# Attention scores on TensorE: the weighing moved ahead of the fourth score tile, PSUM banks split four and two, both outer products on VectorE

## What was changed

`RING` becomes 2 banks for `ps_a` and 4 for `ps_b`. `weigh` for the key tile before is issued behind the third score tile of a key tile instead of behind the fourth, and so is the small work on `ps_m` that stood at the end of a key tile. The projection of keys and values goes from steps 1, 2 and 3 of the first half, two contraction halves in each, to steps 6 to 11, one in each; maxima are spread accordingly (four a step there, two in the other steps of the first half, three in the second half). Maxima, output rows, channels and projection come at other steps. GpSimd splits the keys behind the maxima of the second half, and issues the stores of the keys itself, part by part, instead of SyncE; SyncE loads the keys behind the negated maxima. In the RWKV layer VectorE computes both outer products, where GpSimd had the second. Lines that only follow from this (the startup's banks, a split of `load_stack` into queries and keys) are left out.

```diff
--- before.py
+++ after.py
@@ -69,8 +69,8 @@
 NT = HK * TILES + 1
 STEPA = 3 * NT
 PICKW = (TILES - 1) * P % L + P
-RING = 3
-assert STEPA % RING == 0 and UNITS % RING == 0 and 0 < QC - TILES * P <= TAIL
+RING_A, RING_B = 2, 4
+assert UNITS % RING_B == 0 and 0 < QC - TILES * P <= TAIL
 
 
 VEC = ["ln1_w", "ln1_b", "ln2_w", "ln2_b", "maa_x", "st0", "st1", "st2", "st3", "st4", "decay", "u",
@@ -329,9 +329,6 @@
                     pool.sem_inc(S["turn"], 1)
                     for c in range(CH):
                         nc.gpsimd.tensor_copy(aa[:, c, :, :, 0], state[:, c]).then_inc(S["state_set"], 1)
-                    if s is not None:
-                        pool.wait_ge(S["xh2_ready"], s * 4 + 4)
-                    outer(pool, nc.gpsimd, f, 1)
 
             over_groups(pool, turn)
             pool.wait_ge(early.scanned, SCANS)
@@ -776,6 +773,7 @@
             def turn(e, f, s, m):
                 if s is not None:
                     outer(dve, nc.vector, s, 0)
+                    outer(dve, nc.vector, s, 1)
                 if f is not None:
                     mix(f, 0, front_a, (S["r_done"], f * 2))
                     mix(f, 1, front_b, (S["g_done"], f * 2))
...
@@ -909,44 +907,40 @@
         KST01_SET, V1_SET = 6, 10
         V_TILES = [list(range(8)), list(range(8, NS))]
 
-        KV_STEPS, V_STEPS = (1, 2, 3), (9, 10)
-        MAX_STEP, ROWS_STEP, CHANNELS_STEP, PROJECT_STEP = 4, 5, 7, 8
+        KV_STEPS, V_STEPS = (6, 7, 8, 9, 10, 11), (9, 10)
+        MAX_STEP, ROWS_STEP, CHANNELS_STEP, PROJECT_STEP = (5, 4), 1, 3, 4
 
 
         UNIT_HEADS = (0, 2, 1, 3)
 
-        TAIL_STEPS = (5, 8, 11)
+        TAIL_STEPS = ((0, 2, 5), (5, 8, 11))
 
         def maxima_behind(j, s):
 
-            if j == 0 and s in KV_STEPS:
-                return (0, 1, 3)
-            if j == 0 and s % 4:
-                return (0, 3)
+            if j == 0:
+                return (0, 1, 2, 3) if s in KV_STEPS else (0, 1)
             return (0, 1, 3) if s % 2 else (0, 1, 2)
 
         def plan_of_maxima(j):
 
             todo = [[(2 * p + a, t, chunk) for a in range(2) for t in range(TILES) for chunk in range(3)] for p in range(2)]
-            sides = [1 - UNIT_HEADS[k] // 2 for s in range(NS) for k in maxima_behind(j, s)]
-            kv_sides = [1] * (len(todo[1]) - sides.count(1)) + [0] * (len(todo[0]) - sides.count(0))
-            assert len(sides) + len(kv_sides) == STEPA - 3 and len(kv_sides) == (CH * len(KV_STEPS) if j == 0 else 0)
             plan, until = [], []
             for s in range(NS):
-                plan += [todo[1 - UNIT_HEADS[k] // 2].pop(0) for k in maxima_behind(j, s)]
-                if s in TAIL_STEPS:
-                    plan.append((None, TILES, TAIL_STEPS.index(s)))
-                if j == 0 and s in KV_STEPS:
-                    plan += [todo[kv_sides.pop(0)].pop(0) for _ in range(CH)]
+                for k in range(HK):
+                    if k in maxima_behind(j, s):
+                        plan.append(todo[1 - UNIT_HEADS[k] // 2].pop(0))
+                    if k == WEIGH_BEHIND and s in TAIL_STEPS[j]:
+                        plan.append((None, TILES, TAIL_STEPS[j].index(s)))
                 until.append(len(plan))
             return plan, until
 
+        WEIGH_BEHIND = 2
         PLAN_A, UNTIL_A = zip(*[plan_of_maxima(j) for j in range(2)])
         assert all(len(plan) == STEPA for plan in PLAN_A)
 
         def step_after(j, s):
 
-            return UNTIL_A[j][s] + 1
+            return UNTIL_A[j][s]
 
         block = ctx.enter_context(nc.Block())
 
...
@@ -1072,16 +1066,16 @@
                 load_negmax(2 * b + 1, par, 1)
                 need(S["x3_ready"], b)
                 sp.dma_start(x2b[:, :], x2_dram[b]).then_inc(S["x2_in"], 16)
-                if not is_at(b, B - 1, B - 2):
-                    need(S["kparts_ready"], b + 3)
-                    store_keys(b + 2)
-                    need(S["b_done"], 2 * UNITS * b + UNITS)
-                    load_stack(b + 2, par, 0)
                 if not is_at(b, 0):
                     need(S["y_ready"], b)
                     sp.dma_start(out[b - 1], y_out[:, :]).then_inc(S["out_done"], 16)
+                if not is_at(b, B - 1, B - 2):
+                    need(S["b_done"], 2 * UNITS * b + UNITS)
+                    load_queries(b + 2, par, 0)
                 if not is_at(b, B - 1):
                     load_negmax(2 * b + 2, 1 - par, 0)
+                if not is_at(b, B - 1, B - 2):
+                    load_keys(b + 2, par, 0)
                 if not is_at(b, B - 1, B - 2):
                     need(S["mparts_ready"], b + 3)
                     store_mask(b + 2)
@@ -1112,9 +1106,26 @@
             for i in range(2):
                 nc.gpsimd.memset(mask3[i][:, :, :], 0.0).then_inc(S["pool_set"], 1)
 
+            def store_keys(b, *which):
+
+                for blk, part in enumerate(K_PART):
+                    if part in which:
+                        pool.dma_start(k_blocks[b, :, blk], kp[:, part, :]).then_inc(S["k_out"], 16)
+
             def k_parts(b, par):
+                src, rest = kvt[par][0:KV * HEAD, :], kr[:, :]
                 pool.wait_ge(S["kv_act"], 3 * b + 3)
-                parts(pool, nc.gpsimd, kp, kvt[par][0:KV * HEAD, :], kr[:, :], "kparts", b + 1)
+                nc.gpsimd.tensor_copy(kp[:, 0, :], src).then_inc(S["kparts_high"], 1)
+                pool.wait_ge(S["kparts_high"], b + 1)
+                nc.gpsimd.tensor_tensor(rest, src, kp[:, 0, :], ALU.subtract).then_inc(S["kparts_rest"], 1)
+                store_keys(b, 0)
+                pool.wait_ge(S["kparts_rest"], b + 1)
+                nc.gpsimd.tensor_copy(kp[:, 1, :], rest).then_inc(S["kparts_mid"], 1)
+                pool.wait_ge(S["kparts_mid"], b + 1)
+                nc.gpsimd.tensor_tensor(kp[:, 2, :], rest, kp[:, 1, :], ALU.subtract).then_inc(S["kparts_ready"], 1)
+                store_keys(b, 1)
+                pool.wait_ge(S["kparts_ready"], b + 1)
+                store_keys(b, 2)
 
             def mask_parts(b):
                 pool.wait_ge(S["mask_in"], 16 * b + 16)
...
@@ -1148,18 +1161,18 @@
 
             def body(b, par):
                 max_parts(2 * b + 1)
+                if not is_at(b, 0):
+                    rsqrt(b - 1)
+                    normalise(b - 1)
                 if not is_at(b, B - 1, B - 2):
-                    keys_stored(b + 1)
                     pool.wait_ge(S["kv_done"], 3 * b + 9)
                     if not is_at(b, B - 3):
                         load_ctx(pool, b + 3)
-                    k_parts(b + 2, par)
-
-                if not is_at(b, 0):
-                    rsqrt(b - 1)
-                    normalise(b - 1)
                 if not is_at(b, B - 1):
                     max_parts(2 * b + 2)
+                if not is_at(b, B - 1, B - 2):
+                    keys_stored(b + 1)
+                    k_parts(b + 2, par)
                 if not is_at(b, B - 1, B - 2):
                     mask_parts(b + 2)
                     pool.wait_ge(S["mparts_ready"], b + 3)
@@ -1222,9 +1235,9 @@
 
                 u, t, chunk = PLAN_A[j][step]
                 s0, n = CHUNKS[chunk]
-                dst = ps_a[:, step % RING, 0:n]
-
-                wait(pe, S["max_done"], m * STEPA + step - RING + 1)
+                dst = ps_a[:, (j * STEPA + step) % RING_A, 0:n]
+
+                wait(pe, S["max_done"], m * STEPA + step - RING_A + 1)
                 if t == TILES:
                     if chunk == 0:
                         pe.wait_ge(S[f"kst_in{i}"], tails)
@@ -1282,10 +1295,10 @@
 
                 unit, u = HK * s + k, UNIT_HEADS[k]
                 side = slice(u // 2 * HALF_P, u // 2 * HALF_P + KROWS)
-                dst = ps_b[:, unit % RING, :]
+                dst = ps_b[:, unit % RING_B, :]
                 keys = slice(s * P, s * P + P)
 
-                wait(pe, S["exp_done"], UNITS * n + unit - RING + 1)
+                wait(pe, S["exp_done"], UNITS * n + unit - RING_B + 1)
                 mm = nc.tensor.matmul(dst[:, 0:QC], kst[i][side, u % 2, keys], qst[i][side, u % 2, :],
                                  start=True, stop=not masked, skip_group_check=True)
                 keys = slice(s * P, s * P + (P if s < NS - 1 else LAST))
...
@@ -1354,38 +1367,42 @@
                         scores_a(ahead, step, n + 2, j, (b + par) * (STACK // 2) + STACK, masked, 1 - par)
                     step += 1
 
+                first = j == 0 and is_at(b, 0)
                 for s in range(NS):
                     for k in range(HK):
                         scores_b(i, par, n, s, k, masked)
                         if k in maxima_behind(j, s):
                             step_a()
-                        if s == 0 and k == 1 and not (j == 0 and is_at(b, 0)):
-                            weigh(n - 1, par if j else 1 - par, 1 - j, NS - 1)
-                    if s in TAIL_STEPS:
-                        step_a()
-                    if s >= 1:
```

(86 more changed lines are left out.)

## The program it belongs to

```python
# layer 0, for each token
a = k_t[:, :, :, None] * v_t[:, :, None, :]                    # outer product
out = jnp.einsum('bhk,bhkd->bhd', r_t, u * a + s)
s = a + w_t[:, :, :, None] * s
...
# layer 1
q = hidden_state @ Wq + bq
k = encoder_hidden_state @ Wk + bk
v = encoder_hidden_state @ Wv + bv
...
scores = jnp.einsum('bkgld,bksd->bkgls', q, k) * scale + mask
attn = jax.nn.softmax(scores, axis=-1)
out = jnp.einsum('bkgls,bksd->bkgld', attn, v)
...
x = layernorm(out @ Wo + bo + hidden_state) * gamma + beta
```

## Baseline

| | before |
|---|---|
| time, median of 3 runs | 2835.65 us (2827.94 to 2846.97) |
| profiled execution: its own time / its span | 2845.25 us / 2843.4 us |
| mean granted TensorE clock | 0.92 |
| TensorE busy, whole span | 2309.0 us (81%) |
| VectorE busy | 2123.1 us (75%) |
| ScalarE busy | 1648.0 us (58%) |
| GpSimd busy | 991.7 us (35%) |
| TensorE busy from 2200 to 2700 us | 441.34 of 500 us |
| ScalarE busy from 2200 to 2700 us | 356.16 of 500 us |
| VectorE busy from 2200 to 2700 us | 387.37 of 500 us |
| VectorE busy from 300 to 500 us (RWKV) | 177.04 of 200 us |

### Profiler output for the unedited kernel

How to read it: one execution, slowest core, us unless ns; L and a number is a source line. 1 busy time by engine, 2 the same in 40 slices (tenths; PEclk the granted TensorE clock), 3 DMA queues, 4 the chain that set the end, 5 groups by cost and what they waited for, 6 DMA issues and landing times.

```text
span 2843.4 us, 46126 instructions
## 1 busy us (share of the span) xinstructions
PE 2309.0 (81%) x15361; PEld 760.1 (27%) x15361; DVE 2123.1 (75%) x3450; ACT 1648.0 (58%) x3843; POOL 991.7 (35%) x940
## 2 busy tenths in 40 slices
PE   5677777755398888888888888888888888888887
PEld 2333334333122222222222222222222222222221
DVE  2888898884587777777777777777777777777760
ACT  3233323321037777677777767777777677777774
POOL 2522332320524333343443333434333343443301
PEclk8788888876579999999999999999999999999995
DMA  6355565443533333333333333333333333333200
GB/s 209 96 105 113 100 100 115 66 69 54 125 129 103 112 97 105 103 118 96 112 107 112 96 107 108 109 103 110 113 100 104 103 119 95 113 105 114 67 25 5
DMA packets 171285, 287.12 MB, mean 101 GB/s; under 512 B 83477, under 2 KB 110087, under 8 KB 168871
## 3 DMA queue, kind: packets, MB, share of 16 engines
q1 hardware_dynamic: 152224, 195.57, 28.3%
q0 software_dynamic: 12800, 65.81, 7.1%
q10 hardware_dynamic: 6022, 22.78, 2.5%
HBM read 200.03 MB, written 84.07 MB: 100 GB/s over the span
## 4 chain that ended last, share of the span: by engine, by line
PE 53%; ACT 13%; issue 4%; DVE 3%; DMA 0%; ACTq 0%; SPq 0%; POOL 0%; POOLq 0%; DVEq 0%
PE ps_o L1303 21%; PE ps_b L1289 15%; ACT probs L1484 13%; PE ps_m L1206 6%; PE ps_a L1241 4%; DVE mx L1521 2%; PE ps_a L1234 2%; PE ps_m L1261 1%; PE ps_m L1273 1%; PE ps_m L1217 1%; PE ps_m L1268 1%; PE ps_m L1253 0%; DVE kst L1505 0%; DMA k_blocks<-kp 0%; DVE kp L978 0%
## 5 line engine op out<-in xcount | busy, mean ns | idle before, releaser
L1521 DVE TENSOR_REDUCE mx<-ps_a 128x1 f32<-128x482 f32 (+1 forms) x2496 | 1511.8, 652 | 452.0 <-PE ps_a L1241 443.2
L1484 ACT ACTIVATE probs<-ps_b 128x400 f32<-128x400 f32 (+1 forms) x3072 | 1305.4, 510 | 302.4 <-PE ps_b L1289 299.5
L1289 PE MATMUL ps_b<-qst,kst 51*128 51x400 bf16 x3072 | 783.4, 339 | 231.3 <-ACT probs L1484 212.1
L1241 PE MATMUL ps_a<-kst,qst 48*128 48x482 bf16 (+1 forms) x2304 | 718.9, 377 | 20.7 <-DMA kst<-k_blocks 13.6
L1303 PE MATMUL ps_o<-probs,v 128*9 128x400 f32 x6144 | 669.7, 509 | 0.0
L1289 PEld LDWEIGHTS ps_b<-qst,kst 51*128 51x128 bf16 x3072 | 219.1, 94 | 883.8 <-ACT probs L1484 779.9
L1241 PEld LDWEIGHTS ps_a<-kst,qst 48*128 48x128 bf16 x2304 | 177.5, 94 | 213.1 <-DVE mx L1521 162.6
L301 POOL TENSOR_TENSOR x<-x,xn 128x400 f32<-128x400 f32 x80 | 94.3, 1206 | 293.0 <-DVE x L711 293.0
L1206 PE MATMUL ps_m<-ctx_t,wkv 128*128 128x482 f32 x360 | 194.1, 621 | 0.0
L978 POOL CAST max<-rowmax 128x13 bf16<-128x13 f32 x64 | 12.7, 198 | 511.1 <-DVE rowmax L1528 511.1
L1428 ACT ACTIVATE kvt<-ps_m,bkv 128x482 f32<-128x482 f32 (+1 forms) x90 | 59.6, 662 | 216.6 <-PE ps_m L1206 216.6
(11 more groups left out here) (166 smaller groups left out, 2317.2 us busy)
## 6 DMA issues: line engine op xcount, KB each, us to landing
ctx_t<-in_ctx_t POOLq DMA_DIRECT2D x32, 1444.0 KB, 8.0
k_blocks<-kp SPq DMA_DIRECT2D x192, 180.5 KB
kst<-k_blocks SPq DMA_DIRECT2D x128, 270.8 KB
mask<-mp_dram SPq DMA_DIRECT2D x96, 287.7 KB
mp_dram<-mp SPq DMA_DIRECT2D x32, 846.1 KB
vb<-v_dram SPq DMA_DIRECT2D x128, 200.0 KB, 4.5
ctx_t<-in_mask ACTq DMA_DIRECT2D x25, 722.0 KB, 6.1
mask<-in_mask POOLq DMA_DIRECT2D x32, 564.1 KB, 4.9
```

The lines of the kernel that those rows point to most:

```text
L1241: mm = nc.tensor.matmul(dst, qst[i][rows, u % 2, t * P:(t + 1) * P], kst[i][rows, u % 2, s0:s0 + n], start=True, stop=not masked, skip_gro ...
L1289: mm = nc.tensor.matmul(dst[:, 0:QC], kst[i][side, u % 2, keys], qst[i][side, u % 2, :], start=True, stop=not masked, skip_group_check=True)
L1484: nc.scalar.activation(probs[s % 2][0:rows, u, :], ps_b[0:rows, (HK * s + k) % RING, 0:QC], ACT.Exp)\
L1521: nc.vector.tensor_reduce(mx[j][:, tile, chunk:chunk + 1], ps_a[:, step % RING, 0:n], AX, ALU.max)\
```

## Timing with the edit

Run time went up by 4.2%.

The changed kernel took 2957.47 us (median of 4 runs, 2954.44 to 2969.05) against 2841.2 us for the kernel before beside it (2827.94 to 2846.97): the ratio is 1.0424, 95% interval 1.0372 to 1.0475. It is slower by about 4%, where 2755 us was forecast. The profiled execution has a span of 2952.6 us.

A forecast was written before the change was run, and what follows sets the result against it. The prediction took TensorE, 88% busy, to bound the kernel in attention. It summed 2836 - 141 (waits for exponentials) + 40 (two banks) + 20 (RWKV products) = 2755 us, with a range of 2690 to 2838.

The forecast's parts named there:

- The charge for two banks: In attention, two banks for the maxima mostly suffice; three or four maxima in a row in places cost 40 us.
- The gain: In attention, two thirds of TensorE's 212.1 us wait for exponentials before score tiles goes away, 141 us.
- The RWKV term: In the RWKV layer, eight outer products moved from GpSimd add 28 us of work to VectorE; charged at 20 us.
- the rival path: Attention: keys 3 us late per sequence, two banks costing 90 us, about 2895 us; chance of over 1% slower 0.13.
- The late keys: In attention, projection finishing in step 11, then subtractions, casts, stores and reload, could deliver keys 3 us late for each sequence.
- The other half of the rival: In attention, two banks for the maxima could cost 90 us instead of 40.
- TensorE's busy share: In attention TensorE is busy 88% of the time and so bounds the kernel.

## Afterwards

### Why the prediction was wrong

The main cause of the measured outcome is the third PSUM bank that the maxima lost. With the banks alone set back to three and three, the changed kernel took 2763.36 us instead of 2957.47, faster than the kernel before. The new order makes that loss large: with the same exchange of banks in the old order the kernel took 2903.64 us, 69 us more than before, where the exchange costs 194 us in the new order. In the terms of the change, each worked out as a difference of two measured times:

| term | predicted | measured |
|---|---|---|
| outer products on VectorE (2806.46 - 2834.65) | +20 us | -28 us |
| new order of weighing, projection and maxima, at 3 and 3 banks (2763.36 - 2806.46) | in the -141 us | -43 us |
| fourth bank of the exponentials (2957.47 - 3006.39) | in the -141 us | -49 us |
| third bank of the maxima lost (3006.39 - 2763.36) | +40 us | +243 us |
| sum | -81 us | +123 us |

The second row holds all else that the change does at equal banks, the moved stores of the keys too. The bank terms are those of the new order. The sum starts from the 2834.65 us that the kernel before took beside most of these runs; beside the changed kernel it took 2841.2 us, which makes the loss 116 us. The kernel before spread over some 20 us, so the small terms are rough: the first is a gain of 18 to 47 us by its interval.

**The charge for two banks is the step that failed.** I put 40 us on the lost bank, because VectorE needs 652 ns for a maximum and idles 443.2 us waiting for TensorE; the bank cost 243 us. My reason compares averages. What counts is how many maxima TensorE issues in a row, and what stands behind them in its order. The change puts four between one block of 0.79 us of weighing and the next in five of the six projection steps (the key tiles in which keys and values are projected), where 1.01 us of projection belongs to the block too, and in every other step of the second half. TensorE then stands still until VectorE frees a bank, the block begins late, and VectorE runs dry in it. Such a step with a projection took 3.80 us with two banks and 3.24 us with three, and the second half of a sequence 30.92 us instead of 28.08. I had noticed that three or four stand in a row in places, and took this for a footnote. That VectorE idles showed only that it wasn't short of time on average, and it idled still more afterwards (643.0 us). With maxima of half the columns, 403 ns instead of 651, the same kernel took 2728.81 us.

**The gain was real, and smaller than said.** I took two thirds of the 212.1 us that TensorE waited for exponentials, 141 us. Before the score tiles they did vanish, to 0.1 us, but the weighing, which had waited for nothing, now waited 64.8 us, for ScalarE's copy of `ps_o` and for exponentials. New order and fourth bank together brought 92 us. The order alone, at three and three banks, took the waits for exponentials from 212.4 to 153.8 us; what else it saved or cost within its 43 us wasn't taken apart.

**The RWKV term had the wrong sign.** I charged 20 us because VectorE was busy 177 of 200 us and got 28 us more to do, and I called the product on GpSimd free, since hardly anyone waited for its result. Nobody waited for its result, but VectorE was held up while it ran: `xi`, an input of the mixing that VectorE computes from two tiles in SBUF, took 0.63 us in the median and up to 7.19 us beside the product. VectorE counts as busy while it is held up, so those 177 us were in part waiting. A stall of about 6.5 us in six of the eight turns of the RWKV loop outweighed the 3.48 us of the product. Moving it alone made the kernel 28 us faster, and TensorE's waits for `xi` fell from 49.8 to 9.9 us.

**Of the rival path only one half came true.** As the way to end slower I named the keys that arrive late and two banks that cost 90 us. The late keys played no part: in the changed kernel no wait of TensorE for a transfer shows from 850 to 2700 us, though the keys are split behind the projection of step 11. The other half of the rival, the dearer loss of the bank, is what happened, at 243 us instead of 90.

**TensorE's busy share says less than I took from it.** I began with TensorE, 88% busy in attention, as what bounds the kernel. The new order with 2 and 3 banks and with 3 and 3 banks issues the same 15361 matmuls, at a granted clock of 1.00 in attention, and the page counts 2486.1 us of busy time for the one and 2340.1 us for the other. A maximum's tile that is released alone counts 0.37 us; two released together count 0.54 us in all. So a TensorE that is released tile by tile looks busy while it is not full. The Trainium skill says in Perfetto Trace Analysis, section Identifying the Most-Contended Engine, that matmul busy time is not a good measure of how close one is to the limit, because pipelined matmuls look smaller in the trace; the trace agrees, by these 146 us.

### What to carry to other kernels

Before taking a bank from a ring, write down for one step the order in which the producer issues, and count how many tiles of that ring stand in a row and how long the block behind them is. With r banks, the (r+1)th tile in a row waits until the first has been consumed, and so does everything behind it, however idle the consumer is on average. This bites where the producer fills tiles faster than the consumer empties them, as here, 0.37 us or less against 0.65 us. A consumer's idle time doesn't show that a ring is deep enough; shortening one consumption, or giving the ring back one bank, shows whether it is on the path.

An elementwise instruction that takes many times its median is worth a look at what ran beside it: an engine's work isn't free because nobody waits for its result.

### What the runs showed of the hardware that was not expected

GpSimd and VectorE stopped each other. In the kernel before, the product of 128x3200 on GpSimd took 8.58 us in the median and 6.94 us at least, and a VectorE instruction with two inputs in SBUF issued beside it took up to 7.19 us (`xi`), 7.13 us (`sx`) and 5.71 us (`xr`), where 0.56 to 0.63 us is the median. With the product on VectorE the longest `xi` was 0.64 us, the longest `sx` 0.58 us. An instruction beside the product with one of its inputs in PSUM was not held: four of them, from 74.33 us on, took 2.32 us together, as without it.

Who held whom depended on who came first. At 136 us the product began before `sx`, took 6.94 us, and `sx` stood:

```profile
136.34 6.94 POOL L210 TENSOR_TENSOR aa<-kT,vb 128x3200 f32<-128x3200 f32 x1 [0.95 <-DVE xh L667]
136.58 7.61 DVE L698 TENSOR_TENSOR sx<-xn 128x400 f32<-128x400 f32 x2 [0.32 <-ACT xn L637]
```

At 366 us VectorE was already working: its `sx` ran at full speed until 368.11 us, and the product, recorded from 366.32 us, took 8.58 us. From 368.11 us to its end it is 6.8 us, about what the product takes at its fastest. And VectorE can hold GpSimd: in the changed kernel a copy of 8 columns, 0.66 us in the median, took 7.90 us beside the two products that VectorE now computes (5.78 us in the kernel where the products alone were moved).

```profile
579.10 7.90 POOL L311 COPY xn<-prev 128x8 f32<-128x8 f32 x1 [6.73 <-DMA prev<-in_prev]
579.21 6.89 DVE L210 TENSOR_TENSOR aa<-kT,vb 128x3200 f32<-128x3200 f32 x2
```

The Trainium skill, SBUF — State Buffer, section Who interferes with whom, says that a VectorE instruction with two SBUF inputs contends with a GpSimd instruction that reads SBUF, and that such contention is an exclusive lock; the trace agrees, by 7.73 us for two `xi` beside the product and 1.18 us without it.

The same product took 3.48 us on VectorE and 8.58 us on GpSimd, and there it cost VectorE up to 6.56 us of standing (7.19 instead of 0.63 us).
